# Four input buffers, a three-operation gate split, one cast per FFN chunk and a folded norm in a fused hybrid block

## The diff under test

The statistics stage has four input buffers instead of two, starts its loads ahead of the weights and interleaves two, then six pairs' statistics with the preparation of the weights. The attention stage's loads wait for two of its zeroed buffers instead of five, two of these are zeroed by VectorE, and the 3.2 MB of twiddle constants are loaded from ScalarE's queue at its start rather than at the start of the last stage. The gate's real part uses relu(p+q)+relu(p-q) = max(2p, p+|q|, 0): ScalarE writes idg\*X.real+ib, 2(rd\*X.real+rb) and |idg\*X.imag|, and rectifies one mirror instead of two; VectorE makes three sums instead of four, and two joins as before. The FFN's hidden chunk is cast once for three blocks, from a doubled buffer. The second batch norm is folded into w1 by one matmul, and the MLP reads the loaded chunk itself, so the ScalarE operation that wrote mlp_in is gone.

```diff
             def _(sp):
+                def load(i):
+                    for b in range(2):
+                        sp.dma_start(xb[64 * b:64 * b + C, i % 4, :], x_pair[i, b]).then_inc(s_x[i % 4], 16)
+
+                for i in range(4):
+                    sp.wait_ge(s_pads[i], 1)
+                    load(i)
+                    if i == 1:
+                        sp.dma_start(wsb[:, :], wpack[:, 0:W_N]).then_inc(s_w, 16)
+                        sp.dma_start(psb[:, :], wpack[:, W_N:W_N + P_N]).then_inc(s_w, 16)
+                        sp.dma_start(csb[:, :], cpack).then_inc(s_w, 16)
...
-                with sp.Fori(0, PAIRS // 2) as j:
-                    for e in range(2):
-
-                        sp.wait_ge(xstat.sem, xstat.done(2 * j + e - 2))
-                        for b in range(2):
-                            sp.dma_start(xb[64 * b:64 * b + C, e, :], x_pair[2 * j + e, b]).then_inc(s_x[e], 16)
+                for i in range(4, PAIRS):
+                    sp.wait_ge(xstat.sem, xstat.done(i - 4))
+                    load(i)
...
+                nc.vector.memset(xb[:, 0, :], 0.0).then_inc(s_pads[0], 1)
+                stats(0)
+                stats(1)
                 dve.wait_ge(s_w, 48)
...
+                for i in range(2, 8):
+                    stats(i)
                 dve.wait_ge(s_prep_pow, 3)
...
             def _(sp):
-                sp.wait_ge(s_init2, 5)
+                sp.wait_ge(s_raw0, 1)
+                sp.wait_ge(s_res0, 1)
...
+                act.dma_start(f2[:, :, :].rearrange("p k j -> p (k j)"), twiddles[:, 0:TW_F2]).then_inc(s_tw, 16)
+                act.dma_start(i2[:, :, :].rearrange("p k j -> p (k j)"), twiddles[:, TW_F2:TW_F2 + TW_I2])\
+                    .then_inc(s_tw, 16)
+                act.wait_ge(s_init2, 3)
...
-                def mlp_in(f, k):
-                    act.wait_ge(xm_in[k % XR], 32 * (XR_N[k % XR] * f + k // XR + 1))
-                    nc.scalar.activation(xn[:, k % 2, :], xmi[:, k % XR, :], ACT.Identity,
-                                         bias=bn_bias[1][:, :], scale=bn_scale[1][:, :]).then_inc(up_in.sem, 1)
-
...
-                    for j, (sc, bi) in enumerate((("rd", "rb"), ("idg", "ib"))):
-                        nc.scalar.activation(tr[:, n % TR, j, 0:cnt * NJ].rearrange("p (k f) -> p k f", f=NJ),
-                                             xr[:, :, 0, :], ACT.Identity, bias=w(bi, slice(0, MH)),
-                                             scale=w(sc, slice(0, MH))).then_inc(pt_s.sem, 1)
...
+                    nc.scalar.activation(tile(tr, 1), xr[:, :, 0, :], ACT.Identity, bias=w("ib", own),
+                                         scale=w("idg", own)).then_inc(pt_s.sem, 1)
+                    nc.scalar.activation(tile(tr, 0), xr[:, :, 0, :], ACT.Identity, bias=rb2[own, :],
+                                         scale=rd2[own, :]).then_inc(pt_s.sem, 1)
+                    nc.scalar.activation(tile(ur, 0), xr[:, :, 1, :], ACT.Abs, scale=w("idg", own))\
+                        .then_inc(pt_s.sem, 1)
 
                 def gate_relu(m, n):
                     cnt = X_T[n][1]
-                    for j in range(2):
-                        act.wait_ge(p2_s.sem, p2_s.done(m, 2 * n + j))
-                        buf = ur[:, n % TR, j, 0:cnt * NJ]
-                        nc.scalar.activation(buf, buf, ACT.Relu).then_inc(r2_s.sem, 1)
+                    act.wait_ge(p2_s.sem, p2_s.done(m, n))
+                    buf = ur[:, n % TR, 1, 0:cnt * NJ]
+                    nc.scalar.activation(buf, buf, ACT.Relu).then_inc(r2_s.sem, 1)
...
-                    pe.wait_ge(up_in.sem, up_in.done(f, k))
+                    pe.wait_ge(xm_in[k % XR], 32 * (XR_N[k % XR] * f + k // XR + 1))
...
-                        mm(bank_of["up", HB * k + b][:, 0:CH], w("w1", own)[:, 0:128], xn[own, k % 2, :])\
+                        mm(bank_of["up", HB * k + b][:, 0:CH], w("w1", own)[:, 0:128], xmi[own, k % XR, :])\
                             .then_inc(up_ps.sem, 1)
...
-                    for j, col in enumerate((w("idg", own), nrd[own, :])):
-                        nc.vector.scalar_tensor_tensor(tile(ur, j), xi, col, tile(tr, j), ALU.mult, ALU.add)\
-                            .then_inc(p2_s.sem, 1)
-
-                    for j, col in enumerate((nidg[own, :], w("rd", own))):
-                        nc.vector.scalar_tensor_tensor(tile(tr, j), xi, col, tile(tr, j), ALU.mult, ALU.add)\
-                            .then_inc(p1_s.sem, 1)
+                    dve.wait_ge(pt_s.sem, pt_s.done(m, 3 * n + 2))
+                    nc.vector.scalar_tensor_tensor(tile(ur, 1), xi, nrd[own, :], tile(tr, 1), ALU.mult, ALU.add)\
+                        .then_inc(p2_s.sem, 1)
+                    nc.vector.scalar_tensor_tensor(tile(tr, 1), xi, w("rd", own), tile(tr, 1), ALU.mult, ALU.add)\
+                        .then_inc(p1_s.sem, 1)
+
+                    nc.vector.scalar_tensor_tensor(tile(ur, 0), tile(tr, 0), 0.5, tile(ur, 0), ALU.mult, ALU.add)\
+                        .then_inc(s2_s.sem, 1)
...
+                    dve.wait_ge(s2_s.sem, s2_s.done(m, n))
+                    nc.vector.scalar_tensor_tensor(g[:, n % GR, 0:cnt, 0, :], tile(ur, 0), 0.0, tile(tr, 0),
+                                                   ALU.max, ALU.max).then_inc(g_s.sem, 1)
...
-                        dve.wait_ge(z16_s.sem, z16_s.done(t, n))
-                        dve.nop(nofuse=True)
-                        nc.vector.tensor_copy(hq[:, k % 2, j, :], y16[:, j, :], saturate=False).then_inc(hq_s.sem, 1)
+                        buf = y16[:, k % 2, j, :]
+                        nc.vector.tensor_scalar(buf, buf, fb1[:, j:j + 1], 0.0, ALU.add, ALU.max).then_inc(z16_s.sem, 1)
+                    dve.wait_ge(z16_s.sem, z16_s.done(t, HB * k + HB - 1))
+                    dve.nop(nofuse=True)
+                    nc.vector.tensor_copy(hq[:, k % 2, :, :], y16[:, k % 2, :, :], saturate=False).then_inc(hq_s.sem, 1)
...
+                nc.vector.memset(xmi[:, :, :], 0.0).then_inc(s_xmi, 1)
+                dve.wait_ge(s_xmi, 1)
+                nc.vector.tensor_scalar(xmi[:, :, :], xmi[:, :, :], c("padone"), None, ALU.add).then_inc(s_init3, 1)
                 for bk in bank:
                     nc.vector.memset(bk[:, :], 0.0).then_inc(s_psum, 1)
+                nc.vector.tensor_scalar(fold[:, :], c("ident"), bn_scale[1][:, :], None, ALU.mult).then_inc(s_fold, 1)
...
+                nc.vector.tensor_copy(w("w1"), bank[0][:, 0:256]).then_inc(s_fold, 1)
                 rounds(dve, body)
```

More of the change, by code:

```diff
@@ L160, in build @@
         nrd = sb("minus_rd", [128, 1])
-        nidg = sb("minus_idg", [128, 1])
+        rd2 = sb("twice_rd", [128, 1])
+        rb2 = sb("twice_rb", [128, 1])
         mhalf = sb("minus_half", [128, MH])
@@ L172, in build @@
         bn_bias = [sb(f"bn_bias{n}", [128, 1]) for n in range(2)]
+        f2 = sb("forward_twiddles", [128, K1, 2 * NJ])
+        i2 = sb("inverse_twiddles", [128, NJ, NA])
+        s_tw = sem("twiddles_loaded")
         s_w = sem("weights_loaded")
@@ L178, in build @@
         s_mhalf = sem("minus_half_ready")
-        s_pads = sem("pads_zeroed")
-        s_x = [sem(f"x_loaded{e}") for e in range(2)]
+        s_pads = [sem(f"pads_zeroed{e}") for e in range(4)]
+        s_x = [sem(f"x_loaded{e}") for e in range(4)]
         s_bn_mv = [sem(f"bn{n}_mean_var") for n in range(2)]
@@ L225, in build @@
         s_init2 = sem("attention_buffers_zeroed")
+        s_raw0 = sem("x_group_zeroed")
+        s_res0 = sem("x_residual_zeroed")
         s_zero = sem("score_banks_zeroed")
@@ L268, in build @@
         x_ps = step("dft2_product", NX, 1)
[L269 to L272, removed]
+        pt_s = step("gate_affine_parts", 3 * NX, 1)
+        p2_s = step("gate_mirror_sums", NX, 1)
+        s2_s = step("gate_real_sums", NX, 1)
+        r2_s = step("gate_mirror_relu", NX, 1)
+        p1_s = step("gate_sums", NX, 1)
         g_s = step("gate_ready", 2 * NX, 1)
@@ L290, in build @@
         with ExitStack() as part:
-            xb = sb("x_stats_in", [128, 2, N], at=part)
+            xb = sb("x_stats_in", [128, 4, N], at=part)
             psb = sb("weights_to_prepare", [128, P_N], at=part)
@@ L301, in _ @@
                     sp.sem_inc(s, 32)
[L302 to L305, removed]
-                with sp.Fori(0, PAIRS // 2) as j:
-                    for e in range(2):
-                        sp.wait_ge(xstat.sem, xstat.done(2 * j + e - 2))
-                        for b in range(2):
-                            sp.dma_start(xb[64 * b:64 * b + C, e, :], x_pair[2 * j + e, b]).then_inc(s_x[e], 16)
+                for i in range(4, PAIRS):
+                    sp.wait_ge(xstat.sem, xstat.done(i - 4))
+                    load(i)
             @block.gpsimd
             def _(pool):
-                nc.gpsimd.memset(xb[:, :, :], 0.0).then_inc(s_pads, 1)
+                for e in range(1, 4):
```

(72 more changed lines are left out.)

30 lines of the change are left out of this document (12 added, 18 removed).

## What the kernel has to compute

```python
# x: (32, 48, 56, 56) float32
xn = bn(x, gamma1, beta1)                       # batch statistics over all images
q, k, v = windows(conv1x1(xn, qkv_w, qkv_b))    # 7x7 windows, 4 heads
x = x + conv1x1(unwindows(softmax(q k^T) v), proj_w, proj_b)
h = gelu(conv1x1(bn(x, gamma2, beta2), mlp_w1, mlp_b1))
x = x + conv1x1(h, mlp_w2, mlp_b2)
t = tokens(x)                                   # (32, 3136, 48)
# frequency mixer
h = relu(bn(layernorm(t) @ w1.T));  X = fft(h, axis=1, norm='ortho')
xr = relu(X.real * rd - X.imag * idg + rb)
xi = relu(X.imag * rd + X.real * idg + ib)
t = t + bn(ifft(xr + 1j * xi, axis=1).real @ w2.T)
# FFN: q_mul rounds to fp8e5m2, q_acc to float16
h = relu(q_acc(q_acc(q_mul(layernorm(t)) @ q_mul(W1).T) + q_mul(b1)))
t = t + q_acc(q_acc(q_mul(h) @ q_mul(W2).T) + q_mul(b2))
```

## Baseline

| what | value |
|---|---|
| median of 3 runs | 3172.54 us (3171.48 to 3176.75) |
| profiled execution, time / span | 3180.14 us / 3178.5 us |
| TensorE (PE) busy | 2722.8 us, 86% |
| VectorE (DVE) busy | 2050.2 us, 65% |
| ScalarE (ACT) busy | 2067.8 us, 65% |
| GpSimd (POOL) busy | 481.4 us, 15% |
| statistics / attention / last stage | 0 to 169 us / 169 to 1099 us / 1099 to 3178 us |
| chain that ended last, by engine | PE 39%, ACT 11%, DVE 10%, issue 4% |
| DVE gate sum, 96x256 f32 | 471 ns each, 4 per tile |
| DVE gate join, 96x256 f32 | 413 ns each, 2 per tile |
| DVE cast of the hidden block, 128x448 | 481 ns each, 3 per chunk |

### Its profile

How to read it: one execution, slowest core, us unless ns; L and a number is a source line. 1 busy time by engine, 2 the same in 40 slices (tenths; PEclk the granted TensorE clock), 3 DMA queues, 4 the chain that set the end, 5 groups by cost and what they waited for, 6 DMA issues and landing times.

```text
span 3178.5 us, 134827 instructions
## 1 busy us (share of the span) xinstructions
PE 2722.8 (86%) x56872; PEld 1894.4 (60%) x56872; DVE 2050.2 (65%) x3862; ACT 2067.8 (65%) x4353; POOL 481.4 (15%) x625
## 2 busy tenths in 40 slices
PE   0069999999999688999898999989998999999987
PEld 0057777777777555664664655646646556566464
DVE  2468888888888634646657557466475574674665
ACT  0057777777777556757658667577586585775764
POOL 3022222222222200001011011010010110100101
PEclk9999999999999899999999999999999999999997
DMA  6922222222222200001011010010010100100001
GB/s 114 148 47 66 65 63 66 65 63 66 65 63 66 88 17 17 13 22 32 4 31 29 5 32 16 19 32 12 23 32 2 33 21 13 32 15 20 21 6 28
DMA packets 146430, 124.87 MB, mean 39 GB/s; under 512 B 106064, under 2 KB 139856, under 8 KB 144336
## 3 DMA queue, kind: packets, MB, share of 16 engines
q1 hardware_dynamic: 137936, 101.19, 14.6%
q0 software_dynamic: 8192, 19.28, 1.8%
HBM read 81.86 MB, written 38.54 MB: 38 GB/s over the span
## 4 chain that ended last, share of the span: by engine, by line
PE 39%; ACT 11%; DVE 10%; issue 4%; DMA 0%; DVEq 0%; POOL 0%; POOLq 0%; ACTq 0%; SPq 0%
PE bank L987 39%; ACT gate_t L877 4%; ACT var_rstd L862 3%; DVE gate_t L1212 2%; DVE ffn_hidden L1248 2%; DVE gate_u L1208 2%; ACT gate_u L886 1%; DVE gated L1222 1%; DVE ffn_y L1244 1%; ACT squares L854 1%; ACT var_rstd L865 1%; ACT mlp_in L842 1%; DVE tokens_front L1237 1%; DVE mixer_tokens L1188 1%; ACT mixer_out L896 1%
## 5 line engine op out<-in xcount | busy, mean ns | idle before, releaser
L823 POOL TENSOR_TENSOR out_chunk<-tokens_tail,ffn_o 128x448 f32<-128x448 f32 x112 | 116.3, 1039 | 1845.3 <-DVE ffn_o L1253 1845.3
L631 DVE TENSOR_REDUCE max<-bank 113x16 f32<-113x784 f32 x256 | 248.0, 969 | 64.6 <-PE bank L545 64.6
L987 PE MATMUL bank<-mlp_in,weights 64*128 64x448 f32 (+1 forms) x672 | 227.4, 596 | 64.8 <-DVE tokens_front L1237 25.9
L634 DVE TENSOR_TENSOR shifted<-bank,max 113x784 f32<-113x784 f32 x256 | 249.8, 976 | 32.8
L987 PEld LDWEIGHTS bank<-forward_twiddles,dft 128*96 128x96 f32 x1600 | 198.2, 168 | 113.7 <-DVE gate_t L1212 62.4
L470 ACT ACTIVATE probsT<-bank 113x392 f32<-113x392 f32 x512 | 228.4, 507 | 53.5 <-PE bank L561 53.5
L987 PE MATMUL bank<-forward_twiddles,dft 128*96 128x128 f32 x1600 | 219.8, 281 | 31.3 <-DVE gate_t L1212 22.4
L877 ACT ACTIVATE gate_t<-bank,weights 96x256 f32<-96x256 f32 (+1 forms) x416 | 207.6, 552 | 49.9 <-PE bank L987 49.9
L1266 DVE SCALAR_TENSOR_TENSOR tokens_tail<-bank,bn_offset_col,tokens_tail 128x490 f32<-128x490 f32 (+1 forms) x112 | 76.4, 683 | 242.6 <-PE bank L987 242.6
L987 PE MATMUL bank<-wa,mixer_tokens 128*49 128x96 f32 x4096 | 191.9, 261 | 43.5 <-DVE mixer_tokens L1188 43.5
L545 PE MATMUL bank<-k,q 64*49 64x98 f32 x8192 | 202.7, 247 | 26.1 <-issue 25.4
(11 more groups left out here) (118 smaller groups left out, 5880.1 us busy)
## 6 DMA issues: line engine op xcount, KB each, us to landing
x_stats_in<-x_dram SPq DMA_DIRECT2D x32, 588.0 KB, 10.3
x_group<-x_dram SPq DMA_DIRECT2D x256, 73.5 KB, 2.6
x_residual<-x_dram SPq DMA_DIRECT2D x256, 73.5 KB, 1.9
x_mid<-x_mid_group POOLq DMA_DIRECT2D x256, 73.5 KB, 2.1
xmid_chunk<-x_mid SPq DMA_DIRECT2D x224, 84.0 KB, 2.1
out_dram<-out_chunk SPq DMA_DIRECT2D x224, 84.0 KB, 1.9
forward_twiddles<-twiddles_dram SPq DMA_DIRECT2D x1, 1600.0 KB, 6.6
inverse_twiddles<-twiddles_dram SPq DMA_DIRECT2D x1, 1568.0 KB, 10.7
```

Of the source, the lines that this page charges most:

```text
L631: nc.vector.tensor_reduce(top, src, AX.X, ALU.max).then_inc(mxs.sem, 1)
L634: nc.vector.tensor_tensor(p[PROW, b, :, :, :, 0:WT].rearrange("p r w s t -> p r (w s) t"), src, top.unsqueeze(3).to_broadcast([64 + WT, 2, ...
L823: nc.gpsimd.tensor_tensor(ob[:, k % 2, :], xb[:, tok], o16[:, k % 2, :], ALU.add)\
L987: return nc.tensor.matmul(dst, lhs, rhs, start=start, stop=stop)
```

## On the chip

The edit saved 2.6% of the run time.

The changed kernel takes 3092.78 us (median of 4 runs, 3078.87 to 3103.88) against 3174.22 us (median of 4, 3171.48 to 3176.75): a ratio of 0.9741, with a 95% interval from 0.9701 to 0.9782. The execution that the profile shows took 3092.51 us, with a span of 3090.6 us.

The account below looks back on a forecast made before the run. Bounds were taken as the DMA in statistics, and TensorE, with ScalarE and VectorE ending its waits, in the last stage. Gains of 24 + 2 + 2 + 36 = 64 us gave 3108 us, range 3078 to 3138 us.

Parts of the forecast that it names:

- Statistics: Statistics stage: loads that never pause end near 138 us instead of 162 us, 24 us less, a few more with four buffers.
- The mis-sized term: Statistics stage: 16 pairs at the old cadence of 7.82 us each, from about 3 us on.
- Attention's start: Start of attention: earlier first loads give perhaps 4 us, twiddle loads beside them may take half back, leaving 2 us.
- Passage to the last stage: Last stage's first loads: no twiddles share the DMA, but fold and memsets precede the first matmul; 2 us gained.
- Steady bodies: Last stage, 14 bodies: less ScalarE and VectorE work shortens the first two stretches; 2.6 us a body, 36 us in all.
- Two prices in this step: ScalarE in a steady body: dropping mlp_in takes off 5.4 us, the new gates give back 1.9 us.
- The way to a slower kernel: Last stage: third gate operation costs 47 us over 15 bodies, single cast delays the FFN; 3190 us, slower given 0.03.

## Looking back

### Why the prediction was right, and which terms were not

The time was forecast at 3108 us, between 3078 and 3138 us, with a gain almost certain; it was measured at 3092.8 us, 81.4 us below the 3174.2 us of before. The direction and the two places of the gain were right. Two causes make most of it. One is the statistics stage, whose loads no longer pause: it is 35.5 us shorter in the profile, and with that stage alone changed the old kernel took 3144.8 us instead of 3175.5 us. The other is mlp_in, the batch norm on ScalarE that was folded into the MLP's weights: with that operation put back alone the kernel took 3127.5 us instead of 3092.8 us, and a steady body 124.13 instead of 122.19 us.

- **Statistics, forecast -24 us, measured -35.5 us in the profile.** The mechanism was right: the loads had stopped while VectorE waited for the prepared weights, 22.5 us of it for GpSimd's powers. The mis-sized term is the cadence, taken over from before as 7.82 us a pair, "a few more if four buffers raise the rate". It came to 6.88 us in the profiled execution and to 6.11 to 7.18 us in five other traces with four buffers. With an early start and only two buffers, the stream ended 26.0 us earlier than before, close to the 24 us, at 7.3 us a pair. The other 9.5 us came in the trace with four buffers; as the end of the stream varies by 16 us among six such traces, how much of it the buffers made stays open. In the timed runs the stage alone saved 29 to 31 us, so there the forecast missed by less than in the profile.
- **Attention's start, forecast -2 us, measured +1.5 us over the stage.** It was expected that the twiddle loads would take back half of 4 us; they took all and more. The first group's load was issued 2.1 us after the block began instead of 6.9 us, but 9.3 us passed until its use instead of 3.8 us, so that the use came 0.7 us later in the block than before. The Trainium skill states, in "DMA: Bandwidth & Descriptors", section "Issuing engines are not separate DMA queues", that transfers started by ScalarE and SyncE share the same 16 DMA engines and interleave; the trace agrees, with the 9.3 us. The place that the twiddles left shows the same the other way round: the first chunk of the last stage was in use 9.7 us after its issue beside them, and 2.5 us after its issue without them, in the kernel with mlp_in put back. No run moved the twiddles alone, so that they are the cause is read from the traces and not isolated.
- **Passage to the last stage, forecast -2 us, measured -2.6 us.** The fold's matmul and copies and VectorE's memsets now stand there instead of a load of 9.3 us beside the twiddles. With mlp_in put back and the fold left out the passage took 7.8 us instead of 10.1 us, so the fold cost 2.3 us, once.
- **Steady bodies, forecast -36 us as 14 bodies of -2.6 us, measured -34.1 us over thirteen.** That is 2.6 us a body as forecast, but in part by luck: at full clock a body fell by 2.08 us, from 124.27 to 122.19 us, which makes 27.0 us. The other 7 us came as eight bodies instead of ten had a stretch at the lower clock level, and a cheaper one (1.2 us on average instead of 1.6 us), which no term had. It was right that the gain would be much less than the work removed, and that TensorE holds the rest of a body: the first two stretches shrank by 1.3 and 0.7 us, and the other 82 us stayed. Two prices in this step were too high. From the means of 561 and 416 ns it was reckoned that the gates give ScalarE 1.9 us more a body. The operation that was added, the absolute value, takes 478 ns and not 561 ns, and with mlp_in put back ScalarE was busy 85.26 us against 84.74 us of before: 0.5 us more. mlp_in in turn was worth 4.3 us of ScalarE's time and not 5.4 us, since neighbours overlap.
- **What carries the gain of the last stage.** In a body at full clock, putting back one part at a time cost 1.94 us (mlp_in), 0.69 us (gates) and 0.26 us (cast). The sum is more than the 2.08 us that they gain together, so the parts are not independent: with mlp_in there, the other two are worth 0.14 us. With mlp_in computed but read by nobody the body took 124.13 us as well, so the loss was ScalarE's time and not TensorE's wait. Over the thirteen bodies, clock included, mlp_in put back cost 30.9 us, the old casts 0.3 us and the old gates nothing (1597.4 against 1597.7 us), since with the old gates no body had a stretch at the lower clock level. From the first Gelu table load to the end the traces took 2066.1 us before, 2013.4 us after the change, 2051.3 us with mlp_in put back, 2024.6 us with the old gates and 2024.2 us with the old casts: gates and cast are worth about 11 us each there, but in the first and last bodies, which the prediction left out, and where the mean granted clock was lower by 0.02 to 0.03 in both; how much of the 11 us is clock was not separated.
- **The way to a slower kernel did not come about.** It asked that a third gate operation delay each tile of the first stretch by 0.45 us. One step of that stretch, from the start of one squaring to the start of the next, went from 3.08 us (2055.51 to 2058.59) to 3.17 us (1999.00 to 2002.17), for one rectification went away at the same time. Nor did the single cast hold up the FFN: with three casts a body took 0.26 us more. The Trainium skill says in "ScalarE: Activation LUTs", section "Table sets: the hidden batching unit", that abs, relu and identity lie in every table set, by which Abs brings no table load; the trace agrees, with 16 Gelu table loads in either kernel.
- **The clock and both ends of the last stage were not in the sum.** The first bodies became 5.2 us shorter and the part behind the steady ones, 221 us before, 12.0 us shorter, while its mean granted clock rose from 0.87 to 0.94. No term of the prediction had either. Two further traces compare that last part at nearly the same clock: the old last stage took 218.1 us at 0.91 and the changed one 211.2 us at 0.92. By these, some 7 of the 12 us are work and some 5 us clock, an estimate from one trace each.

Forecast and measurement came 15 us apart because the statistics fell 5 to 7 us further in the timed runs (11.5 us in the profile), and because clock and both ends of the last stage gave what the sum had left out. The profiled execution of before also stood 6 us above its median, so that the profiles differ by 88 us and the medians by 81 us.

### What to carry to other kernels

Where a loader feeds a consumer that first waits for something else, look in the DMA's timeline for slices without traffic. Starting early and putting the consumer's first work ahead of that wait took off 26 us here; what more buffers added, between 2 and 18 us from trace to trace, one trace with two buffers does not settle. In a pipeline where one engine's fixed order has no gaps in a stretch, an operation is priced by the stretch and not by its sum: ScalarE lost 3.8 us of work a body and the body 2.1 us, while 7.3 us less on VectorE were worth 0.14 us as long as mlp_in stayed. Look at the bodies that fill and drain the pipeline as well: in this case the traces put the gain of the shorter gates and casts there, a part of it perhaps the clock's, and not in the steady bodies. A fold into weights, which cost 2.3 us once here, pays where it empties the order of the engine that has no gaps.

### What the runs showed of the hardware that was not expected

The same load code, with the DMA engines busy throughout, ran at different rates in different kernels. The windows from 40 to 100 us, of the changed kernel and then of the old kernel with the new statistics stage:

```profile
40.00:100.00 60.00, 0.00 (x0) 0.00 (x0) 36.91 (x76) 0.00 (x0) 11.13 (x3) 1.00 1.01 176
```

```profile
40.00:100.00 60.00, 0.00 (x0) 0.00 (x0) 37.58 (x78) 0.00 (x0) 12.46 (x3) 1.00 1.01 187
```

At a busy share of 1.01 they moved 176 and 187 GB/s; over the six traces with four buffers it was 167 to 194 GB/s at that share. With old gates the cadence was as short as 6.11 us (102.86 to 108.97 us), with mlp_in unread as long as 7.18 us. From 117.7 to 133.4 us, the aggregation's start spreads by 16 us over six traces of one code. The wider spread of the changed kernel's times, 25 us against 5 us before, is of that size, now that the stage runs at the DMA's rate throughout; that this is its cause was not tested.

The windows of the last 220 us, before and after, show the granted clock as the last figure but two:

```profile
2958.81:3178.50 219.69, 181.82 (x2646) 115.12 (x2642) 137.39 (x311) 128.64 (x272) 29.71 (x35) 0.87 0.07 20
```

```profile
2882.95:3090.60 207.65, 166.31 (x2633) 106.47 (x2631) 123.16 (x250) 123.92 (x266) 30.77 (x35) 0.94 0.07 21
```

TensorE was slowed less there after the change, by 0.06 instead of 0.13 of full speed on average. The levels are 1.2 and 2.4 GHz; the last bodies have no front part, and TensorE was busy for 166 of their 208 us after the change, against 1480 of 1598 us in the steady bodies. In the steady bodies the number with a stretch at the lower level was ten of thirteen before, eight after the change, none with the old gates in the changed kernel and nine with mlp_in put back. No run tells why.

One cast of 128x1344 from float16 to fp8 took 882 ns, where three of 128x448 had taken 481 ns each, 1443 ns together.
